# Stage operations of a four-layer selective scan: other slots, another start, and 256 of 320 columns in the last layer

## What was changed

Order and slots change in three ways, and the amount of work in a fourth.

1. Ahead of the first scan the steps -2 and -1 of the slot loop become one explicit list for each engine. TensorE's first matmul waits for its three inputs and no longer for six. The second half of the first convolution gets a PSUM bank of its own, and batch 1's convolution is issued after step 0's dt matmul. The load and the tap product of layer 1 also move ahead of the first scan.
2. Within a step the silu pieces of the convolution (Ln and Exp) share a slot, and VectorE's xi moves from slots 11 and 15 to 10 and 14, the predicated copy from 10 to 11, the norm from 4 to 5. On ScalarE dt's copy goes from slot 13 to 14, and Relu of dt from 5 to 3.
3. The z gate's Ln goes from slot 11 to 15, and its last Exp from slot 14 to slot 2 of the next step.
4. In the last layer hc, the skip and identity matmuls, z, the gate and the output projection cover columns 64 to 319 (the scans, decays and drives still cover 320).

```diff
+        def conv_bank(n, hf):
+            return P_STAGE if n == 0 and hf else Q_STAGE
+        def first_col(T):
+            return PREP if T // BATCH == LAYERS - 1 else 0
 # GpSimd
-                pool.tensor_tensor(hc[:, s % NBUF], hs[:, s % NBUF], c_s, ALU.mult).then_inc(S["hc_ready"], 1)
+                pool.tensor_tensor(hc[:, s % NBUF, :, lo:], hs[:, s % NBUF, :, lo:], c_s, ALU.mult).then_inc(S["hc_ready"], 1)
...
             taps(0)
+            taps(1)
 # ScalarE, ahead of the first scan
+            conv_exp(0, 0)
+            conv_sigmoid(0, 0)
+            conv_exp(0, 1)
+            conv_sigmoid(0, 1)
+            rstd_of(1)
+            z_copy(0)
+            rows_copy(0)
+            diagonal(0)
+            dt_abs(0)
+            dt_exp(0)
+            dt_square(0)
+            dt_poly(0)
+            dt_mask(0)
+            conv_exp(1, 0)
+            dt_log(0)
+            conv_sigmoid(1, 0)
+            dt_relu(0)
+            dt_copy(0)
+            da0_of(0, 0)
+            da0_of(0, 1)
+            da1_of(0, 0)
+            conv_exp(1, 1)
+            conv_sigmoid(1, 1)
 # ScalarE, in the slots
+                    if s == 2 and T:
+                        gate_sigmoid(T - 1)
+                    if s == 3 and tail:
+                        dt_abs(T + 1)          # Abs and Relu of dt
+                    if s == 4 and head:
+                        rstd_of(T + 2)
+                    if s in (8, 12) and head:
+                        conv_exp(T + 2, s // 12)
+                    if s in (9, 13) and head:
+                        conv_sigmoid(T + 2, s // 13)
+                    if s == 10 and tail:
+                        dt_log(T + 1)
+                    if s == 10:
+                        gate_exp(T)
+                    if s == 11 and tail:
+                        dt_relu(T + 1)         # waits for the predicated copy
+                    if s == 14 and tail:
+                        dt_copy(T + 1)
+                    if s == (15 if tail else 11):
+                        gate_log(T)
 # VectorE, in the slots
+                    if s == 5 and head:
+                        norm_of(T + 2)
+                    if s == 8 and tail:
+                        poly_of(T + 1)
+                    if s == 10 and head:
+                        xi_of(T + 2, 0)
+                    if s == 11 and tail:
+                        pick(T + 1)
+                    if s == 12 and tail:
+                        dt_sum(T + 1)
+                    if s == 14 and head:
+                        xi_of(T + 2, 1)
 # TensorE, ahead of the first scan
-            pe.wait_ge(S["loads"], 96)
+            pe.wait_ge(S["pre_loaded"], 48)
...
+            mean(0)
+            conv(0, 0, (0, 1))
+            conv(0, 1, (0, 1))
+            z(0)
+            mean(1)
+            rows(0)
+            dt_in(0)
+            conv(1, 0, (0, 1))
+            conv(1, 1, (0, 1))
```

More of the change, by code:

```diff
@@ L183, in wait, with z_bank, bank2, bank @@
                 eng.wait_ge(signal, value)
+        def z_bank(n):
+            return Y_BANK if n == 0 else Q_STAGE
+        def conv_bank(n, hf):
+            return P_STAGE if n == 0 and hf else Q_STAGE
         def live(n):
             return 0 <= n < STEPS
[L189 to L193, removed]
+        def first_col(T):
+            return PREP if T // BATCH == LAYERS - 1 else 0
+        def bank2(first, lo=0):
+            return psum[:, first:first + 2, lo:TOK]
+        def bank(b, lo=0):
+            return psum[:, b, lo:TOK]
         def d0(s):
@@ L855, in _ @@
         def _(sp):
[L856 to L859, removed]
+            for dst, src in ((ctx_sb[:, :], ctxT), (pw1[:, :], pre_w1), (pw2[:, :], pre_w2)):
+                sp.dma_start(dst, src).then_inc(S["pre_loaded"], 16)
+            for dst, src in ((par[:, :, :], params.rearrange("l p k -> p l k")), (fn[:, :], fnorm),
+                             (h[:, :, PREP:TOK], xT.rearrange("d (b t) -> d b t", b=BATCH))):
+                sp.dma_start(dst, src).then_inc(S["x_loaded"], 16)
             def load_in(l):
-                sp.dma_start(win[:, l % 2], w_in[l]).then_inc(S["in_loaded"], 16)
+                sp.dma_start(win[:, l % 2], w_in[l]).then_inc(S["in_loaded%d" % (l % 2)], 16)
                 src = w_taps[l:l + 1, :].broadcast_to([128, TAPS * INNER])
-                sp.dma_start(wtap[:, l % 2].rearrange("p a e -> p (a e)"), src).then_inc(S["in_loaded"], 16)
+                sp.dma_start(wtap[:, l % 2].rearrange("p a e -> p (a e)"), src).then_inc(S["in_loaded%d" % (l % 2)], 16)
             def load_pre(l):
@@ L927, in _ @@
             A(ec[:, 0, 0:256], ec[:, 0, 0:256], ACT.Exp, scale=-1.0).then_inc(S["p_r"], 1)
+            act.wait_ge(S["x_loaded"], 48)
+            A(nega[:, :, :], par[:, :, P_A:P_D], ACT.Exp).then_inc(S["nega_ready"], 1)
             act.wait_ge(S["consts"], 6)
@@ L954, in diagonal @@
                       scale=par[:, l, P_D + hf:P_D + hf + 1]).then_inc(S["diag_ready"], 1)
[L956 to L1039, removed]
+            def square(n):
+                act.wait_ge(S["h_ready"], n + 1)
+                wait(act, S["ms_ready"], n)
+                A(sq[:, :], h[:, n % BATCH, :], ACT.Square).then_inc(S["sq_ready"], 1)
@@ new lines, in rstd_of, with conv_exp @@
+            def rstd_of(n):
+                act.wait_ge(S["ms_ready"], n + 1)
+                A(lnms[:, :], bank(R_STAGE), ACT.Ln, bias=EPS).then_inc(S["lnms_ready"], 1)
+                act.wait_ge(S["lnms_ready"], n + 1)
+                A(bank(R_STAGE), lnms[:, :], ACT.Exp, scale=-0.5).then_inc(S["rstd_ready"], 1)
+            def conv_exp(n, hf):
+                act.wait_ge(S["convp_ready"], 2 * n + hf + 1)
+                wait(act, S["xi_ready"], 2 * n + hf - 1)
+                A(ec[:, hf, :], bank(conv_bank(n, hf)), ACT.Relu,
+                  bias=cb40[:, n // BATCH, hf:hf + 1]).then_inc(S["cr_ready"], 1)
+                act.wait_ge(S["cr_ready"], 2 * n + hf + 1)
+                A(ec[:, hf, :], ec[:, hf, :], ACT.Exp, bias=guard, scale=-1.0).then_inc(S["ce_ready"], 1)
@@ new lines, in conv_sigmoid, with rows_copy @@
+            def conv_sigmoid(n, hf):
+                act.wait_ge(S["ce_ready"], 2 * n + hf + 1)
+                A(ec[:, hf, :], ec[:, hf, :], ACT.Ln, bias=1.0).then_inc(S["cl_ready"], 1)
+                act.wait_ge(S["cl_ready"], 2 * n + hf + 1)
+                A(ec[:, hf, :], ec[:, hf, :], ACT.Exp, scale=-1.0).then_inc(S["cs_ready"], 1)
+            def rows_copy(n):
+                act.wait_ge(S["xd_ready"], n + 1)
+                wait(act, S["rows_stored"], 16 * n)
+                wait(act, S["dtp_ready"], n)
+                A(xd[0:XROWS + RANK, :], psum[0:XROWS + RANK, R_STAGE, 0:TOK], ACT.Copy).then_inc(S["row_ready"], 1)
@@ new lines, in z_copy, with dt_abs @@
+            def z_copy(n):
+                lo = first_col(n)
+                act.wait_ge(S["zp_ready"], n + 1)
+                wait(act, S["yz_ready"], n - 2)
+                A(zc[:, n % 3, :, lo:], bank2(z_bank(n), lo), ACT.Copy).then_inc(S["zc_ready"], 1)
+            def dt_abs(n):
+                act.wait_ge(S["dtp_ready"], n + 1)
+                wait(act, S["c3_ready"], n)
+                A(u[:, :, :], bank2(Q_STAGE), ACT.Abs).then_inc(S["abs_ready"], 1)
+                wait(act, S["rlc_ready"], n)
+                A(rl[:, :, :], bank2(Q_STAGE), ACT.Relu).then_inc(S["rl_ready"], 1)
@@ new lines, in dt_exp, with dt_square, dt_poly @@
+            def dt_exp(n):
+                act.wait_ge(S["abs_ready"], n + 1)
+                A(u[:, :, :], u[:, :, :], ACT.Exp, scale=-1.0).then_inc(S["u_ready"], 1)
+            def dt_square(n):
+                act.wait_ge(S["u_ready"], n + 1)
+                wait(act, S["dt_ready"], n)
+                A(c3[:, :, :], u[:, :, :], ACT.Square, bias=nroot, scale=3.0 ** -0.5).then_inc(S["sqr_ready"], 1)
+            def dt_poly(n):
+                act.wait_ge(S["sqr_ready"], n + 1)
+                if n == 0:
+                    act.wait_ge(S["row_ready"], n + 1)
+                elif live(n - 2):
+                    act.wait_ge(S["h_ready"], BATCH + n - 1)
+                else:
+                    act.wait_ge(S["hn_ready"], n + 2)
+                A(bank2(P_STAGE), c3[:, :, :], ACT.Copy, bias=13.0 / 16).then_inc(S["q_ready"], 1)
@@ new lines, in dt_mask, with dt_log, dt_relu @@
+            def dt_mask(n):
+                act.wait_ge(S["u_ready"], n + 1)
+                wait(act, S["pick_ready"], n)
+                A(isbig[:, :, :], u[:, :, :], ACT.Relu, bias=nsmall).then_inc(S["mask_ready"], 1)
+            def dt_log(n):
+                act.wait_ge(S["c3_ready"], n + 1)
+                A(bank2(P_STAGE), u[:, :, :], ACT.Ln, bias=1.0).then_inc(S["lnw_ready"], 1)
+            def dt_relu(n):
+                act.wait_ge(S["pick_ready"], n + 1)
+                act.wait_ge(S["rl_ready"], n + 1)
+                A(bank2(P_STAGE), rl[:, :, :], ACT.Copy).then_inc(S["rlc_ready"], 1)
```

(245 more changed lines are left out.)

90 lines of the change are left out of this document (20 added, 70 removed).

## The computation

```python
def mamba_block(x, ip_w, cw, cb, xp_w, dtp_w, dtp_b, A_log, Dp, op_w):
    xi, z = jnp.split(jnp.einsum("bsd,ed->bse", x, ip_w), 2, axis=-1)
    xi = silu(causal_depthwise_conv4(xi, cw) + cb)             # 256 channels
    dt, Bm, Cm = jnp.split(xi @ xp_w.T, [8, 24], axis=-1)      # 16 states
    dt = softplus(dt @ dtp_w.T + dtp_b)
    dA = jnp.exp(dt[..., None] * -jnp.exp(A_log))
    dBu = dt[..., None] * Bm[:, :, None, :] * xi[..., None]
    h_t = dA_t * h_(t-1) + dBu_t                               # scan over 320 tokens
    y = (h * Cm).sum(states) + xi * Dp
    return (y * silu(z)) @ op_w.T

p = silu(ctx @ pre_w1) @ pre_w2
h = jnp.concatenate([p, x], axis=1)                            # (4, 64 + 256, 128)
for l in range(4):
    h = h + mamba_block(rmsnorm(h, norm_w[l]), ...)
x = rmsnorm(h, final_norm_w)[:, 64:, :]                        # own tokens only
```

## Baseline

| what | before |
|---|---|
| median of three runs | 988.32 us (986.79 to 989.27) |
| profiled execution, its span | 987.34 us, 985.4 us |
| busy PE / DVE / ACT / POOL | 809.9 / 773.1 / 640.1 / 634.5 us |
| first scan starts | 57.11 us |
| first hc starts, last hc group ends | 59.18 us, 682.83 us |
| POOL busy from 330 to 370 us, from 640 to 670 us | 37.05 of 40 us, 30.00 of 30 us |
| DVE busy from 330 to 370 us | 35.87 of 40 us |

### One profiled run, no edit

The page is one execution under the profiler, slowest core; times in us unless marked ns, Lnnn a source line. Parts: engine busy times, 40 slices in busy tenths (PEclk is TensorE's granted clock), DMA queues, the critical chain, the costliest instruction groups (busy, mean ns, idle before and its releaser), DMA issues. The chain is left out here.

```text
span 985.4 us, 11588 instructions
## 1 busy us (share of the span) xinstructions
PE 809.9 (82%) x3124; PEld 504.4 (51%) x3124; DVE 773.1 (78%) x1366; ACT 640.1 (65%) x1408; POOL 634.5 (64%) x558
## 2 busy tenths in 40 slices
PE   3687888977877888788778887867899999989978
PEld 1244545544544554455445553433566665558953
DVE  1179988989989889999898898996587877847723
ACT  2467868777878677778696786754566666635423
POOL 1069989989999989998899899997200000013300
PEclk9869999999999899989998999898899999999979
DMA  2557524416416324244162342500000000000000
GB/s 72 193 190 271 215 74 175 168 59 208 162 55 246 112 108 162 94 181 162 56 216 90 131 162 78 191 1 0 1 1 1 1 0 1 1 1 1 1 0 21
DMA packets 16082, 95.14 MB, mean 97 GB/s; under 512 B 3188, under 2 KB 5592, under 8 KB 7832
## 3 DMA queue, kind: packets, MB, share of 16 engines
q1 hardware_dynamic: 16024, 94.48, 26.9%
HBM read 93.30 MB, written 1.18 MB: 96 GB/s over the span
## 5 line engine op out<-in xcount | busy, mean ns | idle before, releaser
L1259 POOL TENSOR_TENSOR hc<-hs,bc 128x640 f32<-128x640 f32 x256 | 397.9, 1555 | 29.5 <-DVE hs L1118 26.9
L1343 PE MATMUL psum<-hc,ident 128*128 128x320 f32 x1024 | 331.5, 461 | 59.3 <-POOL hc L1259 59.1
L1343 PEld LDWEIGHTS psum<-hc,ident 128*128 128x128 f32 x1024 | 199.7, 201 | 179.1 <-POOL hc L1259 101.2
L1250 POOL TENSOR_TENSOR drive<-uu,bc 128x320 f32<-128x320 f32 x256 | 224.6, 878 | 39.4 <-DVE uu L1133 39.4
L1118 DVE TENSOR_TENSOR_SCAN hs<-psum,drive 128x320 f32<-128x320 f32 x256 | 209.0, 816 | 48.1 <-ACT psum L937 44.9
L1111 DVE TENSOR_TENSOR_SCAN hs<-drive,psum 128x320 f32<-128x320 f32 x256 | 205.7, 803 | 0.0
L937 ACT ACTIVATE psum<-dt,nega 128x320 f32<-128x320 f32 x256 | 133.6, 522 | 73.8 <-DVE hs L1118 72.5
L1301 PE MATMUL psum<-hn,wtap 128*128 128x320 f32 x256 | 98.2, 517 | 49.8 <-DVE xi L1151 45.0
L946 ACT ACTIVATE drive<-dt,nega 128x320 f32<-128x320 f32 x256 | 138.5, 547 | 0.0
L1128 DVE TENSOR_TENSOR psum<-psum,bc 128x320 f32<-128x320 f32 x256 | 122.4, 478 | 1.5
L384 POOL COPY dt<-hs 128x256 f32<-128x256 f32 (+1 forms) x8 | 3.1, 397 | 182.9 <-DVE hc L353 170.4
(11 more groups left out here) (148 smaller groups left out, 1163.3 us busy)
## 6 DMA issues: line engine op xcount, KB each, us to landing
bc<-x_scratch SPq DMA_DIRECT2D x64, 1280.0 KB, 6.4
wtap<-w_taps SPq DMA_DIRECT2D x4, 512.0 KB, 7.6
win<-w_in SPq DMA_DIRECT2D x4, 256.0 KB, 6.8
wq<-w_q SPq DMA_DIRECT2D x2, 512.0 KB, 8.9
wo<-w_o SPq DMA_DIRECT2D x2, 512.0 KB, 12.9
x_scratch<-xd SPq DMA_DIRECT2D x16, 40.0 KB, 1.5
h<-xT SPq DMA_DIRECT2D x1, 512.0 KB, 4.2
wout<-w_out SPq DMA_DIRECT2D x4, 128.0 KB, 5.9
```

What stands on the lines that cost most here:

```text
L1250: pool.tensor_tensor(dbu1[:, s % NBUF, :], uu1[:, n % 2, :], row(n, s, 1), ALU.mult)\
L1259: pool.tensor_tensor(hc[:, s % NBUF], hs[:, s % NBUF], c_s, ALU.mult).then_inc(S["hc_ready"], 1)
L1343: i = mm(bank(Y_BANK + hf), ident[:, :], hc[:, s % NBUF, hf, :], start=False, stop=s == STATES - 1)
```

## On the chip

New time over old: 0.9567, so faster.

The changed kernel takes 946.18 us (median of four runs, 942.16 to 947.49) against 988.64 us before: a ratio of 0.9567, 95% interval 0.9533 to 0.9600, so 42.5 us less. The profiled execution after took 942.16 us with a span of 940.2 us; it is the fastest of the four.

A forecast was written before the change was run, and what follows sets the result against it. The prediction took GpSimd to bound the scans, with VectorE close behind and the bound in the last layer. Its terms, 18 + 2 + 11 + 13 = 44 us, gave 944 us, between 930 and 959.

The forecast's parts named there:

- GpSimd bounds the scans and stands idle once a step: Scans: GpSimd's two products cover nearly all the time, with some 1.8 us of waiting in a step of about 39.3 us.
- TensorE's late second half holds back ScalarE's decay, that VectorE's scan, that GpSimd, for 1.5 us a step: First 12 steps: xi a slot earlier and its two activations together remove most of the wait, 1.5 us each, 18 us.
- The start: first scan 11 us sooner: Ahead of the scans: two waits go, matmuls come earlier; first scan near 46 us instead of 57.11, 11 us sooner.
- the tap product: Ahead of the first scan: moving the tap product there gives 2 us.
- The columns: 13 us in the last layer: Last layer: hc shrinks by a fifth, VectorE bounds with 36 us against 39 (37 in the last two); about 13 us.
- Attention keeps its length: Attention: its length was claimed to stay the same, so it adds nothing to the sum.
- The way to a slower kernel: Gate's Exp, Relu and dt's later copy hold ScalarE's decays, GpSimd stands 3 us more a step: about 995 us; slower 0.03.

## Review

### Why the prediction was right, and which of its steps missed

The forecast was 944 us, between 930 and 959, faster with a chance of 0.95; 946.18 us was measured. The main cause of the gain is one wait: once a step (one layer and batch, 16 states) TensorE stood 1.5 to 3.7 us until VectorE's xi, the silu product of the convolution's first half, had read that half out of the shared PSUM bank. With xi one slot earlier that wait is at most 1.2 us in the first three layers, and GpSimd, the bound, works there almost without idle time. With such a wait alone put back into the changed kernel, 3.3 us on average, it took 980.92 us, and with xi and the masked copy beside it alone put back in their old slots 981.26 us, against 946.18. That the sum of 44 us came so near to the 42.5 us measured is in part luck, as the start and the columns below show.

- **GpSimd bounds the scans and stands idle once a step.** Right. Its idle time before hc, its product of the scans with C, was 18.4 us in 400 us and is 1.9 us in 300 us. The step looked at after the change is 37.1 us long with GpSimd busy throughout.
- **TensorE's late second half holds back ScalarE's decay, that VectorE's scan, that GpSimd, for 1.5 us a step.** Right in kind and size for the first three layers: 18 us were summed over 12 steps, and steps 1 to 11 went from 433.0 to 415.4 us. One half of the reason was wrong: the forecast gave the credit to the earlier xi and to the silu's two activations in one slot. With ScalarE's old slots and VectorE's new ones the kernel took 947.37 us, so beside VectorE's new slots ScalarE's moves were worth nothing measurable.
- **What made GpSimd's idle time so long was left out.** TensorE's granted clock fell during or behind the wait in most steps: in the kernel before, ScalarE got the second half 4.9 to 5.2 us after TensorE went on in 11 of 14 steps, and 3.5 us after in the three where the clock stayed at 1.00. With xi alone late, two steps had the same wait (1.94 and 1.93 us): at a granted clock of 1.00 the 13 matmuls up to ScalarE's start took 3.54 us and GpSimd had no idle time, at 0.67 they took 5.14 us and GpSimd stood 0.99 us. With the wait alone put back the same count took 6.38 us at 0.54 in one step. A clock of 1.00 is the upper of the two levels, 2.4 GHz; a mean of 0.54 is nearly all at the lower, 1.2 GHz. The Trainium skill's page "TensorE: Matmul & The Clock Gate" (HAM oscillation) shows a kernel whose waits for DMA between bursts of matmuls throttle the array again in every round; the trace agrees in kind, with a wait for VectorE in place of one for DMA, by the 0.54 and 0.67 against 1.00.
- **The start: first scan 11 us sooner.** Mis-sized, on two sides that nearly cancelled. It came 15.5 us sooner (57.11 to 41.56 us). The dt matmul came 10.9 us sooner (36.97 to 26.09 us), 4.1 of it by the earlier first matmul; dt's copy, which no longer stands behind batch 1's second half of the convolution, came 15.3 us sooner (54.93 to 39.62 us). That second half then fell between the first scans: step 0 went from 39.8 to 42.9 us, although the tap product of 2.3 us had left it. In all 12.5 us in the profile, 13 forecast with the tap product. In the profile of the changed kernel with all 320 columns, where this part is the same, it is 11.0 us, and with the new start alone the kernel was 9.4 us faster than before.
- **The columns: 13 us in the last layer.** The size of the stretch was right (150.8 to 138.5 us, 12.3 less), the credit wrong. The sum took 39 us a step as the base, which still held the wait that the slots take away. With all 320 columns in the changed kernel it took 952.07 us, so the columns are worth 5.9 us, or 7.7 us when each kernel is taken by its ratio to the runs of before beside it: VectorE, busy for 35.5 of the 36.3 us of a step of the last layer, leaves part of hc's shorter time unused, as GpSimd needs 33.0 us there. The profile of that kernel puts 8.4 us into the last layer, but compares the slowest of its four executions with the fastest of the changed kernel's. The rest of the last layer's gain belongs to the slots, which in all are worth 24.6 us (970.74 us with the old ones).
- **Attention keeps its length.** Nearly: from the last hc to the end 302.6 us became 299.8, most of the difference in the gate and projection right behind the last hc.
- **The way to a slower kernel** (the gate's Exp in slot 2, Relu behind the masked copy) did not come about: with the gate's Exp and dt's copy back in their old slots the kernel took 947.37 us. Relu does wait 1.27 us for the copy in the step looked at, and GpSimd has no idle time there.

Still open: with xi and the masked copy alone in their old slots the kernel took 981.26 us, 10.5 us more than with all old slots together (970.74 us). Most of its steps lie near 40.6 us, while those with all old slots vary between 38.5 and 40.5 us from step 2 to 11. TensorE's wait is longer there, 3.6 us on average against 3.0. That the masked copy's wait for a Ln of ScalarE, which now sits one slot later, is the reason was read from one step (0.35 us) and not tried alone.

### What to carry to other kernels

When the bound engine idles once a period, follow the waits backwards to the first one and look for a shared buffer there; moves by one slot on engines other than the bound were worth more here (24.6 us) than a fifth off the bound engine's main product in the last layer (6 to 8 us). A TensorE wait can cost more than its length: with the clock down behind it, the same 13 matmuls took 5.14 us instead of 3.54. Work saved in one stage and a wait removed from it must not both be counted from the same base.

### What the runs showed of the hardware that was not expected

VectorE's xi (128x320, float32) took 0.526 us in the median with one input in PSUM and 3.284 us (0.527 to 5.044 us) with both inputs in SBUF, in a kernel where GpSimd made its products beside it; with that one operand copied to SBUF the kernel with xi late took 977.41 us although TensorE's wait was gone. In the step looked at, xi started at 277.07 us and ended at 280.49, 0.36 us after GpSimd's last product in a row had ended. The Trainium skill's page "SBUF — State Buffer" (Who interferes with whom) says that a VectorE instruction with two SBUF inputs contends with a GpSimd instruction that reads SBUF, over a shared read port; the trace agrees with its 3.28 against 0.53 us, and PSUM was the cheaper place for that operand here.
